# The output scatter of an expert layer: indices read from the loaded block, and the slot held until the scatter has landed

**Profile.** One profiled execution on the slowest core, in us unless ns is written; L12 is line 12 of the kernel. 1 busy time (PEld: TensorE's weight loads), 2 busy tenths in 40 slices (PEclk: granted clock), 3 DMA queues, 4 the chain that ended last, 5 costly groups with the idle time before them and its releaser, 6 DMA issues.

```text
span 266.2 us, 5780 instructions
## 1 busy us (share of the span) xinstructions
PE 227.9 (86%) x1374; PEld 177.3 (67%) x1375; DVE 156.7 (59%) x591; ACT 145.0 (54%) x383; POOL 106.6 (40%) x183
## 2 busy tenths in 40 slices
PE   6989999999999999999999999944099698897920
PEld 5868666777776777776776675443098697796920
DVE  2376544759768859768568567155502556676820
ACT  2336575586686586686666665423004566776800
POOL 3840020320830730730701703520750647777770
PEclk9999999999999999999999999985559979999975
DMA  4999970011200211200211200100226535555300
GB/s 120 301 334 382 308 160 4 1 39 43 80 0 1 80 39 39 80 0 4 80 39 39 83 0 21 61 0 0 83 80 164 141 90 152 171 133 148 105 4 0
DMA packets 18810, 24.03 MB, mean 90 GB/s; under 512 B 4593, under 2 KB 14068, under 8 KB 18788
## 3 DMA queue, kind: packets, MB, share of 16 engines
q1 hardware_dynamic: 14724, 12.22, 16.9%
q0 software_dynamic: 4064, 11.56, 12.4%
HBM read 10.12 MB, written 12.01 MB: 83 GB/s over the span
## 4 chain that ended last, share of the span: by engine, by line
PE 75%; issue 7%; DVE 4%; ACT 3%; DMA 3%; POOL 3%; SPq 1%; POOLq 1%; ACTq 0%; DVEq 0%
PE ps_u L997 20%; PE ps_s L972 17%; PE ps_t L984 10%; PE ps_s L1126 7%; PE ps_t L1135 7%; PE ps_m L1009 2%; PE ps_m L935 2%; PE ps_m L1027 2%; POOL expert_rows L454 2%; PE ps_s L943 1%; DMA wv_sb<-in_L_attn_Wv 1%; PE ps_m L1021 1%; PE ps_m L1118 1%; ACT pay L768 1%; PE ps_m L928 1%
## 5 line engine op out<-in xcount | busy, mean ns | idle before, releaser
L997 PE MATMUL ps_u<-probsT,values 128*128 128x512 f32 x128 | 65.7, 599 | 0.7 <-ACT probsT L815 0.7
L972 PE MATMUL ps_s<-keysT,qT 128*128 128x512 f32 (+1 forms) x192 | 54.3, 419 | 1.6 <-DVE keysT L530 1.1
L454 POOL DMA_INDIRECT expert_rows<-pay,position x32 | 32.2, 1007 | 50.8 <-DVE scan L676 36.6
L815 ACT COPY probsT<-ps_t 128x512 f32<-128x512 f32 x56 | 31.9, 585 | 33.5 <-PE ps_t L984 33.4
L484 POOL DMA_INDIRECT out<-probs x39 | 38.3, 982 | 24.4 <-ACT probs L899 13.5
L806 ACT ACTIVATE probs<-ps_s,neg_max 128x1024 f32<-128x1024 f32 x32 | 35.8, 1118 | 20.8 <-DVE neg_max L555 10.5
L555 DVE TENSOR_REDUCE neg_max<-ps_s 128x1 f32<-128x1024 f32 x32 | 39.1, 1224 | 12.4 <-PE ps_s L972 11.5
L972 PEld LDWEIGHTS ps_s<-keysT,qT 128*128 128x128 f32 x192 | 34.9, 188 | 13.9 <-issue 5.3
L984 PEld LDWEIGHTS ps_t<-ident,probs 128*128 128x128 f32 x256 | 30.8, 140 | 14.8 <-issue 8.1
L984 PE MATMUL ps_t<-ident,probs 128*128 128x128 f32 x256 | 37.2, 273 | 0.0
L907 ACT ACTIVATE probs<-ps_s,probs 128x128 f32<-128x128 f32 x78 | 24.4, 364 | 8.3 <-PE ps_s L1126 5.9
(11 more groups left out here) (112 smaller groups left out, 294.3 us busy)
## 6 DMA issues: line engine op xcount, KB each, us to landing
probs<-expert_rows SPq DMA_DIRECT2D x39, 130.0 KB, 2.3
expert_rows<-pad_rows POOLq DMA_DIRECT2D x1, 2600.0 KB, 21.1
expert_rows<-pad_rows POOLq DMA_DIRECT2D x1, 2470.0 KB, 12.0
values<-xn SPq DMA_DIRECT2D x8, 256.0 KB, 2.3
w_sb<-in_L_ffn_w SPq DMA_DIRECT2D x1, 1024.0 KB, 18.9
w_sb<-in_L_ffn_w SPq DMA_DIRECT2D x2, 512.0 KB, 17.6
out<-probs POOLq DMA_INDIRECT x39, 2.3
x_all<-in_L_attn_x SPq DMA_DIRECT2D x2, 256.0 KB, 3.2
```

The source lines that it names most:

```text
L454: pool.indirect_dma_start(out=table[:, :], out_offset=bass.IndirectOffsetOnAxis(ap=position[:, s, j:j + 1], axis=0), in_=pay[:, s, j, :], ...
L815: act.copy(probsT[:, c % 2, :], ps_t[c % 2][:, :]).then_inc(pT_copied[c % 2], 1)
L972: last = pe.matmul(ps_s[j % 2][:, h * G:(h + 1) * G], qT[:, s, qh, j * P:(j + 1) * P], keysT[:, kh, bass.ds(b * N + h * G, G)], start=(n = ...
L997: pe.matmul(ps_u[:, :], values[:, c, :], probsT[:, c % 2, :], start=(c == 0), stop=(c == KC - 1)).then_inc(mixed, 1)
```

**Timings so far.**

| | us |
|---|---|
| median of 3 runs (lowest, highest) | 264.45 (264.39, 267.1) |
| span of the profiled execution | 266.2 |
| TensorE, VectorE, ScalarE, GpSimd busy | 227.9, 156.7, 145.0, 106.6 |
| load of block 0 issued | 200.0 |
| last output of VectorE (L750) begins | 255.5 |
| last scatter (L484) begins on GpSimd | 258.91 |
| copies of the index column (L899), ScalarE, 39 | 7.4 in sum, 189 ns each |

**Task.**

```python
x = x + attention(layernorm(x), Wq, Wk, Wv)        # softmax over 1024 keys
z = layernorm(x)
scores = softmax(z @ w_router + b_router)          # 8 experts
e, p = argmax(scores), max(scores)
out = x + p * (relu(z @ w1[e] + b1[e]) @ w2[e] + b2[e])   # e and p are each row's own
```

**Modification.** The copies of the index column, their tiles and their semaphore go. The scatter takes its indices from the loaded block. A load waits for the arrival of the scatter that last used the slot, in place of VectorE's output and the copy.

```diff
-        block_token = [carve(1).bitcast(I32) for _ in range(RING)]
...
             def load_block(a, n, _):
-                free = number(a, n) + 1 - RING
-                wait(sp, b_done, free)
-                apart(sp)
-                wait(sp, b_token, free)
+                wait(sp, b_out[a % RING], 16 * uses(a, n))
                 apart(sp)
                 rows = table_blocks[bass.ds(number(a, n), 1), :, :].rearrange("n p c -> p (n c)")
                 sp.dma_start(block_in[a % RING], rows).then_inc(b_in[a % RING], 16)
...
                 pool.wait_ge(b_done, number(a, n) + 1)
                 apart(pool)
-                pool.wait_ge(b_token, number(a, n) + 1)
-                apart(pool)
                 pool.indirect_dma_start(
                     out=out_rows, in_=block_out[a % RING], in_offset=None,
                     out_offset=bass.IndirectOffsetOnAxis(
-                        ap=block_token[a % RING], axis=0),
+                        ap=block_in[a % RING][:, C_TOKEN:C_TOKEN + 1].bitcast(I32), axis=0),
...
-            def tokens_of(a, n):
-                act.wait_ge(b_in[a % RING], 16 * (uses(a, n) + 1))
-                wait(act, b_out[a % RING], 16 * uses(a, n))
-                apart(act)
-                act.copy(block_token[a % RING], block_in[a % RING][:, C_TOKEN:C_TOKEN + 1].bitcast(I32))\
-                   .then_inc(b_token, 1)
...
                 transposed(a, n)
                 if a > 0:
                     relu(a - 1, n)
-                tokens_of(a, n)
```

More of the change, by code:

```diff
@@ L218, in build_layer @@
         b_xT = sem("b_xT")
-        b_token = sem("b_token")
         b_up = sem("b_up")
```

**Forecast.** GpSimd's scatters were taken to set the end, with no slack to win back delays from the new slot loop. Losses at the turns at blocks 15, 23 and 31 gave 264.45 + 2.4 = 266.9 us, range 264.8 to 269.6.

**After the run.** New time over old: 1.026, so slower.

The changed kernel takes 272.68 us (median; 272.02 to 273.72) against 265.28 us for the kernel before (264.39 to 267.1). The ratio is 1.026, with a 95% interval from 1.020 to 1.032: 7.4 us slower.

The account below looks back on a forecast made before the run.

Parts of the forecast that it names:

- GpSimd sets the pace before, with a backlog of 3 us at the end: Block stage: scatters run without pauses, 1.33 us a block; the last begins 3 us after VectorE's last output.
- The copies given up bring nothing: ScalarE's copies, 0.19 us each, hardly touched by the chain: no gain counted, nor for GpSimd's lost wait.
- A transpose can't begin before the scatter of eight blocks earlier plus 4.75 us: Slot loop: 2.3 us from scatter start to landing, 2.3 for the load, about 0.15 for SyncE.
- From a transpose to the scatter that hangs on it, 2.8 us: After transpose(23): transpose, up and down about 1.5 us, VectorE 0.8, dispatch 0.5, then scatter 21.
- Only the turns of the loop lose time, 1 us each at two of them and 0.1 to 0.5 at the first: Loop turns: about 1 us lost at each of blocks 23 and 31, 0.1 to 0.5 at block 15.
- The turn counted on TensorE alone: Loop turn: TensorE loads expert numbers for 1.5 us more, which with a 1.06 us step delays transpose(23) to 235.1.
- The forecast way out, that GpSimd's backlog takes up the delay: Block stage: earlier landings or overlapped register loads let the 3 us backlog absorb everything; time stays 264.5 us; no separate chance.

**Why the prediction was right in kind and too small.**

The main cause of the measured 7.4 us is the held slot: with eight slots, the lap from a scatter through its landing, the next load into the slot and the steps behind that load takes longer than GpSimd's scatters need for as many blocks. The kernel before with only its loads' wait changed took 273.4 us, the changed kernel 272.7, and the changed kernel with twelve slots 264.6.

- **GpSimd sets the pace before, with a backlog of 3 us at the end.** Right. Its scatters follow each other every 1.28 us, the last one began 3.1 us after VectorE's last output had ended (258.91 and 255.81), and the kernel before gained nothing measurable from twelve slots (265.6 us).
- **The copies given up bring nothing.** Right: without copies and without the hold the kernel took 265.1 us, ratio 0.9985 (0.9944 to 1.0025). ScalarE's 0.19 us a block were not on the path.
- **A transpose can't begin before the scatter of eight blocks earlier plus 4.75 us.** Right for most laps: 4.64 and 4.75 us for blocks 29 and 37 in the changed kernel's chain. But the sum took the landing and the load at their medians, and some were longer: it is 5.20 us for block 21, 5.49 for block 22 and 6.55 for block 19, each of which waited for its load. Scatter 11, whose slot block 19 takes, took 4.11 us to land. The Trainium skill, page "DMA: Bandwidth & Descriptors", section "Anatomy of one DMA — SWDGE (gpsimd) path", gives a DMA of GpSimd a fixed 2.0 us, most of it the wait for the write's receipt, plus the bytes at 436 GB/s; for a scatter of at most 64 KB that is an estimate of at most 2.15 us. The trace is near it in the median, 2.3 us from the scatter's start to its landing, and not in the longest.
- **From a transpose to the scatter that hangs on it, 2.8 us.** This step failed, in its size and in its path. The forecast went by TensorE's order: transpose(t+2), up, down(t), VectorE, scatter(t), where up and down are an expert's two matmuls and the relu between them is ScalarE's. The binding order is VectorE's: the copy of first weights for block t+3 stands ahead of output(t), and it waits for relu(t+1), as the weights have two buffers. From the start of transpose(21) to the end of VectorE's output of block 19 that took 2.56 us (230.61 to 233.17), where 2.3 was counted. A scatter that finds GpSimd idle begins 0.86 us after the output has ended (block 20, 236.13 to 236.99), where 0.5 was counted; in the kernel before it was 0.98 (block 20, 234.76 to 235.74), so the trace that was at hand had it. From transpose(29) to scatter 27 it is 246.69 - 243.24 = 3.45 us, and from transpose(37) to scatter 35 it is 259.14 - 255.70 = 3.44.
- **Only the turns of the loop lose time, 1 us each at two of them and 0.1 to 0.5 at the first.** This is where the sum broke: 2.4 us were forecast and 7.4 measured. With 2.8, the lap over six blocks came to 4.75 + 2.8 = 7.55 us, just under six scatters, 6 x 1.276 = 7.66, so blocks away from a turn were counted as free. With 3.4 it is 8.2. The changed kernel shows it where no turn stands between: scatters 21 to 27 take 246.69 - 238.60 = 8.09 us, and scatters 30 to 36 take 260.62 - 252.34 = 8.28. In the kernels without any register loads of expert numbers the hold still cost 5.6 us (269.2 us for the changed one, 263.6 for the one before).
- **The turn counted on TensorE alone.** Too small as well: VectorE turns its loop at the same blocks, with 1.30 us of register loads that stand in the chain between the outputs of blocks 19 and 20. Scatters 14 to 21, across a turn, took 11.91 us, where 10.1 to 10.3 were forecast and 9.31 measured before.

How the 7.4 us divide can be read in part from the changed kernel's profile. From scatter 5 to 13, 13 to 21, 21 to 29 and 29 to 37 it took 11.92, 13.19, 12.35 and 10.95 us; the kernel with neither copies nor hold took 10.71, 10.49, 10.38 and 10.33. So the three laps with a turn lost 1.2, 2.7 and 2.0 us, the second with the late landing of scatter 11 in it, and the last, without a turn, 0.6. Leaving out the register loads puts less on the turns: by it their register loads account for 7.4 - 5.6 = 1.8 us of the loss, a difference of medians that is uncertain by an estimated 2 us. How laps, turns and late landings share the loss stays open; that the hold causes it does not.

The forecast way out, that GpSimd's backlog takes up the delay, did not come about: the changed kernel had no backlog at block 12, where GpSimd waited 1.68 us for VectorE.

**What to carry to other kernels.**

Before a buffer is held longer, add up its whole lap (producer's start to landing, the semaphore, the reload, and then each engine's program order up to the next use, with the longest landings in the trace beside the median), and compare it with what the pacing engine needs for as many steps as the lap really spans: here six of the eight slots, as the output of block t stands behind work for blocks t+2 and t+3. If the two are close, as 7.55 and 7.66 us were in this forecast, count every lap as a possible loss and not only those with a hiccup in them, or make the ring deeper: twelve slots took the whole loss away here. Giving up work on an engine that is not on the path, as ScalarE's copies were, pays for nothing of this.

**What the runs showed of the hardware that was not expected.**

- In the changed kernel an indirect DMA on GpSimd follows the one before it with a pause of 0.30 us when work is waiting, but begins 0.86 us after the end of the VectorE instruction that releases it when GpSimd is idle. So a pacing engine that is made to wait loses more than the wait.
- A landing can hang on a single one of its sixteen arrivals at the semaphore. Of scatter 11's in the changed kernel, fifteen were in by 223.79 us, 2.35 us after its start, and the last came at 225.55. In the changed kernel without register loads one load took 4.53 us (block 17's, issued at 221.57), with fifteen in at 224.10 and the last at 226.09. In both stretches one packet of 16 KB moved on the instruction queue (from 223.17 us for 1.28 us, and from 223.08 for 1.51); whether it held the late arrival back, no run shows. The kernel before has such landings too, up to 3.6 us, and its slack takes them up; a ring without slack passes them on.
- In the profiled execution of the kernel before, TensorE's granted clock was 0.50 (1.2 GHz) from 213 to 215 us, behind a turn of 2.34 us without a matmul. In that of the changed kernel it was 1.00 from 208 to 217 us, behind a turn of 2.16 us at the same place.
